# Cross attention on raw context tables, in a pipeline of five stages

## The diff under test

The context is no longer normalised. The mean is taken out by folding a centring matrix into the weights (`wka`, `wva`, and the folded query `qk`); the inverse deviation of a row is applied to the transposed softmax (`pt`), and the bias is multiplied by the deviation, which is put in as a 97th feature: by rows into the last column of `ytm` (`column`), by columns into the last row of a second, transposed table `yT` (`store_deviations`, three DMAs a quarter of the context). Since keys are then too large by the deviation, the floor of the key norm is no longer a constant: it is the squared deviation times 1e-16 (`cap`), written to memory and read back to all partitions. The chunk transposes of the loop go; key and score products read `yT`. Loads are cut in quarters and put into the loop; the loop has 20 steps. The latents are transposed in blocks of 128, which makes two matmuls of the last softmax transpose. The context stays in SBUF for the fourth block, which only sets its 97th feature to one again.

```diff
+def context_quarter(nc, S, dram, sp, k):
+    rows, cols = (B * NKC * (DC + 1) // QUARTERS, B * SC // QUARTERS)
+    sp.dma_start(S.ytm[:, k * rows:(k + 1) * rows], dram["y_tm"][:, k * rows:(k + 1) * rows]).then_inc(S.ytm_in[k], 16)
+    sp.dma_start(S.yT[0:DC, k * cols:(k + 1) * cols], dram["y_t"][0:DC, k * cols:(k + 1) * cols]).then_inc(S.yt_in[k], 16)
+def first_loads(nc, S, dram, sp, mask):
+    sp.dma_start(S.wts[:, 0:FIRST_WTS], dram["wts"][:, 0:FIRST_WTS]).then_inc(S.wts_in, 16)
+    sp.dma_start(S.const[:, FIRST_CONST:SECOND_CONST], ...).then_inc(S.const_rest_in, 16)
+    context_quarter(nc, S, dram, sp, 0)
...
+    context_quarter(nc, S, dram, sp, 1)
+def later_loads(nc, S, dram, sp, k):
+    if k == 0:
+        context_quarter(nc, S, dram, sp, 2)
+    elif k == 1:
+        context_quarter(nc, S, dram, sp, 3)
+        sp.dma_start(S.wts[:, FIRST_WTS:], dram["wts"][:, FIRST_WTS:]).then_inc(S.wts_rest_in, 16)
+    elif k == 2:
+        sp.dma_start(S.const[:, SECOND_CONST:], dram["const"][:, SECOND_CONST:]).then_inc(S.const_last_in, 16)
+    else:
+        sp.dma_start(S.wd[:, 0:4 * 2048], dram["wd"][:, 0:4 * 2048]).then_inc(S.wd_in, 16)
...
+        def deviations(act, k):
+            act.wait_ge(var_ready, k + 1)
+            nc.scalar.activation(of_group(dev, k), of_group(dev, k), ACT.Ln, scale=1.0 / DC, ...)
             act.wait_ge(dev_log, k + 1)
+            nc.scalar.activation(of_group(std, k), of_group(dev, k), ACT.Exp, scale=0.5).then_inc(std_ready, 1)
+            nc.scalar.activation(of_group(rstd, k), of_group(dev, k), ACT.Exp, scale=-0.5).then_inc(rstd_ready, 1)
...
+        def store_deviations(sp, k):
+            sp.wait_ge(std_saved, k + 1)
+            for c in range(NKC):
+                width = min(KC, SC - c * KC)
+                row = S.yT[DC:DA, k * GROUP_B * SC:(k + 1) * GROUP_B * SC].rearrange("o (b s) -> o b s", s=SC)
+                sp.dma_start(row[:, :, c * KC:c * KC + width], std_t[slice(c, GROUP, NKC), 0:width]).then_inc(std_in[k], 16)
+            sp.wait_ge(cap_saved, k + 1)
+            sp.dma_start(dram["caps"][k * GROUP:(k + 1) * GROUP, :], cap_t[:, :]).then_inc(cap_out, 16)
...
-                for n in range(GROUP):
-                    normalise(dve, n)
...
-                    nc.scalar.copy(raw[:, u, :], raw_ps[:, u % 2, :]).then_inc(raw_saved, 1)
...
+                        nc.tensor.matmul(QK[2 * h + k][0:DA, :], wkt[rows, :], qview[rows, h * B // 2:(h + 1) * B // 2, k, :],
+                                         start=True, stop=True).then_inc(qk_ready, 1)
...
-            LAGS = (("key0", 1), ("score", 3), ("untwist", 6), ("turn0", 0), ("key1", 1), ("norm", 2), ("max", 3), 
-                    ("turn", 4), ("turn1", 0), ("z", 5))
+            LAGS = (("key0", 0), ("score", 1), ("key1", 0), ("untwist", 4), ("turn", 2), ("z", 3), ("max", 1), ("norm", 0))
...
+            @block.sync
+            def _(sp):
+                for k in range(GROUPS):
+                    if k:
+                        store_deviations(sp, k)
+                    later_loads(nc, S, dram, sp, k)
+                    sp.wait_ge(cap_out, 16 * (k + 1))
+                    for m in (2 * k, 2 * k + 1):
+                        if m >= 2:
+                            sp.wait_ge(clip_ready, 2 * m - 2)
+                        for j in range(2):
+                            first = 4 * m + j
+                            rows = dram["caps"].rearrange("(b c) s -> b (c s)", c=NKC)[slice(first, first + 3, 2), 0:SC]
+                            sp.dma_start(cap[64 * j:64 * j + 64, 2 * (m % 2):2 * (m % 2) + 2, :],
+                                         rows.partition_broadcast(64)).then_inc(cap_in[m % 2], 16)
...
-                                mm = nc.tensor.transpose(x_ps[0:DC, c * KC:(c + 1) * KC], ctx_tm[:, b * NKC + c, 0:DC],
-                                                         C("ident")[0:KC, 0:KC])
...
+                            if b % GROUP_B == 0:
+                                pe.wait_ge(S.yt_in[b // GROUP_B], 16)
+                                pe.wait_ge(std_in[b // GROUP_B], 16 * NKC)
...
-                            nc.tensor.matmul(k_ps[b % 2][:, 0:SC], wkg[:, :], xh[:, b % 4, :],
+                            nc.tensor.matmul(k_ps[b % 2][:, 0:SC], wka[:, :], S.yT[0:DA, b * SC:(b + 1) * SC],
                                              start=True, stop=True).then_inc(k_ready, 1)
...
-                                nc.tensor.matmul(o[:, 0:SC], q, kraw[:, b % 6, :], start=True, stop=True)
+                                nc.tensor.matmul(o[:, 0:SC], qk[:, b, :, :].rearrange("c h q -> c (h q)"),
+                                                 S.yT[0:DA, b * SC:(b + 1) * SC], start=True, stop=True)
...
-                            nc.tensor.transpose(t_ps[0:NQ, 384:512], p[:, i % 2, SC:KEYS],
-                                                C("ident")).then_inc(t_ready, 1)
+                            for j in range(2):
+                                at = (2 * i + j) % BT * NQ
+                                mm = nc.tensor.matmul(t_ps[at:at + NQ, 384:512], p[:, i % 2, SC:KEYS], C("ident"),
+                                                      start=True, stop=True)
...
-                            nc.scalar.activation(kraw[:, b % 6, :], k_ps[b % 2][:, 0:SC], ACT.Identity,
-                                                 bias=bk[:, 0:1]).then_inc(kraw_ready, 1)
+                            nc.scalar.activation(ksq[:, b % 4, :], k_ps[b % 2][:, 0:SC], ACT.Square).then_inc(ksq_ready, 1)
...
-                            nc.gpsimd.tensor_tensor(ksq[:, b % 4, :], kraw[:, b % 6, :], kraw[:, b % 6, :],
-                                                    ALU.mult).then_inc(ksq_ready, 1)
...
-                            nc.vector.tensor_scalar(kinv[:, i % 2, 0:SC], m_ps[:, 0:SC], 1e-16, None,
+                            if i % 2 == 0:
+                                dve.wait_ge(cap_in[i // 2 % 2], 32 * (i // 4 + 1))
+                            nc.vector.tensor_tensor(kinv[:, i % 2, 0:SC], m_ps[:, 0:SC], cap[:, i % 4, :],
                                                     ALU.max).then_inc(clip_ready, 1)
...
+                        for chunk in islice(chunks, 3):
+                            statistics(chunk)
...
-                sp.dma_start(S.yT[0:DC, :], dram["y_t"][0:DC, :]).then_inc(S.yt_in, 16)
-                sp.dma_start(S.yT[DC:DC + 1, :], dram["y_t"][DC:DC + 1, :]).then_inc(S.yt_in, 16)
-                sp.dma_start(S.ytm[:, :], dram["y_tm"]).then_inc(S.ytm_in, 16)
+                sp.dma_start(S.yT[DC:DC + 1, :], dram["y_t"][DC:DC + 1, :]).then_inc(S.row_in, 16)
```

More of the change, by code:

```diff
@@ L91, in _ @@
             pool.wait_ge(S.const_in, 32)
[L94 to L99, removed]
+QUARTERS = 4
+def context_quarter(nc, S, dram, sp, k):
[4 more added lines that the diff above has]
+    sp.dma_start(S.wts[:, 0:FIRST_WTS], dram["wts"][:, 0:FIRST_WTS]).then_inc(S.wts_in, 16)
+    sp.dma_start(S.const[:, FIRST_CONST:SECOND_CONST], dram["const"][:, FIRST_CONST:SECOND_CONST]).then_inc(S.const_rest_in, 16)
+    context_quarter(nc, S, dram, sp, 0)
     for j in range(2):
[L101 removed]
+        sp.dma_start(mask[64 * j:64 * j + 64, :],
                      dram["mask"][j:j + 1, :].partition_broadcast(64)).then_inc(S.mask_in, 16)
[L103 to L104 removed]
+    context_quarter(nc, S, dram, sp, 1)
[9 more added lines that the diff above has]
+        sp.dma_start(S.wd[:, 0:4 * 2048], dram["wd"][:, 0:4 * 2048]).then_inc(S.wd_in, 16)
 def norm_stage(nc, S, name, src, dst, eps, feats=D, centre=None, mean=None, gain=None, shift=None,
[L108 removed]
+               tables=False, before=None, within=None, ready=None, banks=None, scale=1.0, twice=None, scratch=None):
     with ExitStack() as own:
@@ L242, in statistics, with of_group @@
+        std_in = [sem(f"std_in{k}") for k in range(GROUPS)]
+        def of_group(t, k):
+            return t[:, k * GROUP:(k + 1) * GROUP]
         def statistics(n):
-            nc.vector.bn_stats(stats[:, n, :], ctx_tm[:, n, 0:DC]).then_inc(stats_ready, 1)
+            nc.vector.bn_stats(stats[:, n % GROUP, :], ctx_tm[:, n, 0:DC]).then_inc(stats_ready, 1)
         def moments(dve, k):
@@ L268, in deviation @@
             act.wait_ge(dev_log, k + 1)
[L269 to L279, removed]
@@ new lines, in turn_deviations, with save_std @@
+        def turn_deviations(pe, k, bank):
+            pe.wait_ge(std_ready, k + 1)
+            if k:
+                pe.wait_ge(std_saved, k)
+                pe.wait_ge(cap_saved, k)
+            nc.tensor.transpose(bank[0:GROUP, 0:KC], of_group(std, k), C("ident")[0:KC, 0:KC]).then_inc(std_turned, 1)
+        def save_std(act, k, bank):
+            act.wait_ge(std_turned, k + 1)
+            if k:
+                act.wait_ge(std_in[k - 1], 16 * NKC)
+            nc.scalar.copy(std_t[:, :], bank[0:GROUP, 0:KC]).then_inc(std_saved, 1)
@@ new lines, in cross_stage @@
+        with ExitStack() as inner:
```

(230 more changed lines are left out.)

259 lines of the change are left out of this document (126 added, 133 removed), and 2 rows, old and new, of the table NEG.

## The program it belongs to

```python
xn = layernorm(ctx, ln_x_g, ln_x_b); ln = layernorm(latents, ln_l_g, ln_l_b)
q = ln @ Wq.T
kv = concat([xn @ Wkv.T, ln @ Wlkv.T], axis=1); k, v = split(kv)
qn = rmsnorm(q, qn_g) * SCALE;  kn = rmsnorm(k, kn_g)        # per head
attn = softmax(where(mask, qn @ kn.T, -max))                 # 257 + 32 keys
x = x + (attn @ v) @ Wo.T + bo
```

## The kernel as it stood

| what | value |
|---|---|
| median of 3 executions | 749.5 us (748.48 to 751.04) |
| the profiled execution | 745.17 us, span 743.3 us |
| busy over the span | PE 641.4 us, DVE 467.9, ACT 345.2, POOL 128.3 |
| queries' block, 20 to 41 us | PE 14.82 us, DVE 19.35, ACT 11.35, POOL 5.54 |
| loop, 60 to 100 us | PE 38.10 us, DVE 36.11, ACT 33.07, POOL 15.29 |
| loop, 100 to 120 us | PE 19.98 us, DVE 9.34, ACT 14.66, POOL 7.67 |
| third block, 300 to 370 us | PE 69.96 us at a clock of 1.00, 191 GB/s of DMA |

### Profiler output for the unedited kernel

The page is one execution under the profiler, slowest core; times in us unless marked ns, Lnnn a source line. Parts: engine busy times, 40 slices in busy tenths (PEclk is TensorE's granted clock), DMA queues, the critical chain, the costliest instruction groups (busy, mean ns, idle before and its releaser), DMA issues. The chain is left out here.

```text
span 743.3 us, 15898 instructions
## 1 busy us (share of the span) xinstructions
PE 641.4 (86%) x6117; PEld 373.7 (50%) x6117; DVE 467.9 (63%) x1147; ACT 345.2 (46%) x832; POOL 128.3 (17%) x241
## 2 busy tenths in 40 slices
PE   2779999788999767999999686597879999999996
PEld 1445665375767544444443342495335555555552
DVE  3978955236656424466466435754377888988992
ACT  2558875324555552322221326003464666666652
POOL 0223332002222111100000000480021212212210
PEclk9759999899999997999999998799998999999997
DMA  7930000030000000499100000003000000001000
GB/s 227 296 145 1 2 2 1 1 107 1 0 1 1 1 0 1 165 265 223 67 0 1 1 1 0 1 1 114 0 15 20 28 28 26 26 29 38 27 16 16
DMA packets 9356, 35.27 MB, mean 47 GB/s; under 512 B 2617, under 2 KB 3769, under 8 KB 8513
## 3 DMA queue, kind: packets, MB, share of 16 engines
q1 hardware_dynamic: 8098, 30.03, 13.6%
q0 software_dynamic: 1184, 4.23, 1.9%
HBM read 29.76 MB, written 0.56 MB: 41 GB/s over the span
## 5 line engine op out<-in xcount | busy, mean ns | idle before, releaser
L1847 POOL COPY vblk<-e5d_v 32x128 f32<-32x128 f32 x128 | 37.4, 292 | 180.3 <-ACT e5d_v L2100 128.1
L1218 ACT ACTIVATE f2b_sil<-f2b_g_ps 128x512 f32<-128x512 f32 x44 | 26.3, 597 | 80.3 <-PE f2b_u_ps L1196 80.3
L1263 DVE TENSOR_TENSOR f2b_hid<-f2b_sil,f2b_u_ps 128x512 f32<-128x512 f32 x44 | 30.1, 686 | 43.8 <-ACT f2b_sil L1218 43.7
L2135 ACT ACTIVATE e5d_p<-e5d_p 128x512 f32<-128x512 f32 x64 | 40.2, 628 | 20.0 <-DVE e5d_p L2155 20.0
L2151 DVE TENSOR_REDUCE e5d_nmax<-e5d_s_ps 128x16 f32<-128x512 f32 x64 | 44.3, 692 | 7.0 <-PE e5d_s_ps L2028 4.6
L1195 PE MATMUL f2b_g_ps<-h,wd 128*128 128x512 f32 x88 | 46.8, 614 | 1.1 <-DVE f2b_hid L1263 1.1
L1196 PE MATMUL f2b_u_ps<-h,wd 128*128 128x512 f32 x88 | 45.8, 603 | 0.0
L1210 PE MATMUL f2b_y_ps<-f2b_hid,wd 128*128 128x512 f32 x88 | 44.2, 597 | 1.7 <-DVE f2b_hid L1271 1.7
L2155 DVE TENSOR_TENSOR e5d_p<-e5d_s_ps,e5d_nmax 128x512 f32<-128x512 f32 x64 | 44.3, 692 | 2.2
L2028 PE MATMUL e5d_s_ps<-kblk,e5d_qt 64*32 64x256 f32 x1024 | 42.9, 392 | 1.2 <-DVE e5d_t_p L1106 1.2
L2061 PEld LDWEIGHTS e5d_t_o_ps<-vblk,e5d_pt 128*32 128x32 f32 x2048 | 23.2, 112 | 39.4 <-issue 30.3
(11 more groups left out here) (401 smaller groups left out, 1376.3 us busy)
## 6 DMA issues: line engine op xcount, KB each, us to landing
wd<-in_wd SPq DMA_DIRECT2D x1, 5120.0 KB, 35.2
wd<-in_ffn SPq DMA_DIRECT2D x11, 384.0 KB, 5.9
f2b_gate_bc<-gates POOLq DMA_DIRECT2D x8, 512.0 KB, 6.1
kblk<-e5d_kt SPq DMA_DIRECT2D x120, 32.0 KB, 1.9
ytm<-in_y_tm SPq DMA_DIRECT2D x1, 3492.0 KB, 40.6
yT<-in_y_t SPq DMA_DIRECT2D x1, 3084.0 KB
ytm<-in_y_tm SPq DMA_DIRECT2D x1, 2619.0 KB, 24.0
w<-in_qkvo SPq DMA_DIRECT2D x1, 2060.0 KB, 7.6
```

The lines of the kernel that those rows point to most:

```text
L1847: return engine(to, v_sb[b * NQ:(b + 1) * NQ, u % 2, :, j * NQ:(j + 1) * NQ] .rearrange("p t (g d) -> p t g d", g=4))
L2135: nc.scalar.activation(p[:, n % 2, :, :], p[:, n % 2, :, :], ACT.Exp, scale=DHS ** -0.5).then_inc(e_ready, 1)
```

## On the chip

New time over old: 1.0249, so slower.

The changed kernel takes 768.35 us (median of 4 executions, 763.75 to 772.48) against 748.99 us (746.84 to 751.04): ratio 1.0249, 95% interval 1.0211 to 1.0287, so slower by 2.5%. Executions of one kernel differ by up to 2.5% here, together with the granted clock of the whole run, and every ratio in this text compares the faster executions of either kernel, so that it can differ from the ratio of the medians. The profiled execution took 764.73 us, span 762.7 us (before 743.3).

What follows compares the result with a forecast made beforehand. The prediction took a VectorE and ScalarE chain to bound the kernel ahead of the loop, TensorE inside it. Minus 14 (earlier start), minus 2 (loop), plus 11 (floor waits) made 749.5 into 744.5 us, range 731 to 756.

Steps and rivals of the forecast that it cites:

- The queue works in order: Queue of the large loads: floors of the key norm return behind 1.7, 2.7 and 4.2 MB ahead of pairs 0, 4, 12.
- The waits cost 3, 3 and 6 us: In the loop, floors behind large loads cost about 3, 3 and 6 us, perhaps 1 us absorbed: plus 11 us.
- The prediction's own reading: Profile before the change: the second of two large loads issued next to each other landed 11 us after the first.
- the likeliest case: Whole kernel: 749.5 becomes 744.5 us, with waits at plus 11 us; chance of being faster 0.55.
- its way to the slower side: In the loop: each wait drops TensorE's clock; waits and slow steps come to 24 us, 757 us; slower had chance 0.30.
- The start of the loop comes 14 us earlier: Ahead of the loop: normalising, a barrier and copies go, so the first product moves from 42.17 to near 28 us.
- A ring of scale, mask, maximum and logarithm: In the loop: with exponential, about 4.1 us a step, 5.5 us in six steps where VectorE also takes twelve statistics.
- the 4.3 us forecast: TensorE's loop step: chunk transposes go (0.75 us), two matmuls replace one transpose (plus 0.25 us), 4.3 us instead of 4.8.
- the loop gains 2 us without the waits: In the loop: the ring limits the gain to about 2 us; without waits the whole kernel would take 733 us.
- The pipeline with fewer steps between a product and its use: In the loop: key norm one step ahead of scores; the experiments' rival makes this the limit, above 760 us, no chance given.

## Looking back

### Why the prediction was wrong

The forecast was 744.5 us, faster; the kernel took 768.35 us against 748.99 us. The main cause of the slowdown is the queue: the floors of the key norm, 128.5 KB a DMA, were issued behind the large loads of the same quarter of the context, on the same queue, and came only after them. VectorE waited 25.6 us for them, before pairs 0, 4 and 12 (10.1, 6.3 and 9.0 us; 0.2 us before pair 8, where only 676 KB stood ahead). With the floors issued ahead of the loads, and nothing else changed, all these waits went, the loop over the pairs fell from 115.6 to 89.9 us and the kernel was no longer slower than the one before (ratio 0.9877, interval 0.981 to 0.9944, against 1.0249, interval 1.0211 to 1.0287). The difference of the ratios, 0.037 of some 750 us, is about 28 us, and the intervals leave some 6 us either way; the traces of the loop give 25.7 us. That is the price of the order.

Point by point:

- *The queue works in order, and the floors of pairs 0, 4 and 12 wait behind the loads.* Right, with the right pairs named. The Trainium skill, page "DMA: Bandwidth & Descriptors", section "Queues, rings and completion order", says that each DMA engine takes the descriptors of one queue in the order of its ring; the runs agree, 10.1 us to landing behind the loads and 3.2 us ahead of them.
- *The waits cost 3, 3 and 6 us, 1 us absorbed: 11 us.* This is the step that failed: the term was mis-sized, 11 us against about 28 us. Two parts are missing. First, each wait was priced too low, without a working: VectorE waited 10.1, 6.3 and 9.0 us. The prediction's own reading, 5.2 MB in the 11 us between two landings, gives the estimate that 1.7, 2.7 and 4.2 MB take about 4, 6 and 9 us; it was near for pairs 4 and 12. The loads were also slower than that reading, which stands for some 470 GB/s: the DMA engines moved 185 GB/s on average from 30 to 42 us and 233 from 55 to 69 us, and the 2.7 MB ahead of pair 4 were issued from 55.1 us on, with the floors behind them there only at 68.7 us. Second, the clock was left out of the likeliest case: behind the waits of pairs 4 and 12 TensorE ran at half clock, and a step took 7.7 and 6.8 us instead of 4.14 us (at pair 0 it had been at half clock already). The prediction had this as its way to the slower side, waits and slow steps at 24 us and 757 us in all; it was the likely case, not the far one. With TensorE fed with unused matmuls through the waits, which still came to 27.3 us, the kernel took 757.86 us, and the step behind pair 12 took 4.14 us; but the loop of that run was only 3.3 us shorter, so how much of the 28 us is clock is not settled.
- *The start of the loop comes 14 us earlier.* 11.7 us were measured (42.17 to 30.49 us); right in kind. Part of what is missing lies in the folded query: TensorE waits 1.42 us for the latent keys before its last products.
- *A ring of scale, mask, maximum and logarithm holds the step at 5.5 us where VectorE also takes statistics.* Wrong in the main: a step with twelve statistics took 4.14 us (57.26 to 61.40 us), with TensorE gapless, so TensorE stayed the limit and its step was shorter than the 4.3 us forecast. The ring shows only where two such steps follow each other: behind them TensorE waited 0.80 us for ScalarE's exponential (before 95.59 us).
- *So the loop gains 2 us without the waits, and the whole takes 733 us.* Right in the numbers, by luck, since the reason is wrong. With constant floors and a constant 97th row no wait for a DMA is left in the loop, and it took 87.3 us against 89.8 us before; the kernel came to a ratio of 0.9794 (0.9748 to 0.9839), 734 us of 749. Its late steps save 0.64 us each (4.78 to 4.14 us), but its first ones run at half clock: TensorE was busy 28.40 of 30 us from 30 to 60 us, at a clock of 0.55, where the loop before had 19 us at 0.56.
- *The pipeline with fewer steps between a product and its use.* That it is too tight as such is ruled out by the kernel with the floors issued first, which keeps it.

What stays open: the stages behind the loop, with nearly the same work, took 611.3 us before, 616.6 us after the change, 620.8 us with the floors first and 611.0 us with constant floors and a constant row. These differences go with the granted clock (from 300 to 400 us behind the loop's end 0.88 before, 0.86 after, 0.79 with the floors first, 0.88 with the constants) and were not traced to the change. Also open is whether a second queue for the floors would have done as well as the order.

### What to carry to other kernels

A small transfer that the critical chain needs soon should not be issued behind a large one on the same queue; here that cost some 28 us of 768. List, for each wait on a DMA, the bytes that stand ahead of it, and issue what is due first. Price such a wait with the clock that follows it, since TensorE came back at half speed behind two of the three waits here (at the third it was there already), and count it into the likeliest case. Loads that are moved from an idle stretch into a busy loop were not free here: what stood behind them in the queue was waited for.

### What the runs showed of the hardware

A short gap can be enough for the clock to fall. In the changed kernel, before pair 12, TensorE stood 1.85 us, and the matmuls behind took 1.13 us where the same ones had taken 0.66 us at 98.78:

```profile
98.78 0.66 PE L579 MATMUL c0b_s<-yT,c_qk 97*64 97x257 f32 x4
...
104.21 0.80 PE L563 MATMUL c0b_k<-yT,c_wka 97*128 97x257 f32 x2 [1.85 <-issue]
104.94 1.13 PE L579 MATMUL c0b_s<-yT,c_qk 97*64 97x257 f32 x4
```

The length of the gap alone does not tell. With the floors issued first a gap of 1.85 us at the same place was followed by full clock for over a microsecond (0.67 us for the key products at 91.87) and only then by half clock; with TensorE fed, a gap of 2.46 us before pair 0 was followed by full clock (0.65 us for the products at 43.38).

And the clock need not rise soon: with constant floors and a constant 97th row TensorE had a granted clock of 0.55 from 30 to 60 us while it was busy for 28.40 us of them; with the floors issued first it was 0.74 in the same 30 us, with TensorE busy for 27.77 us. The runs do not show why.

One row more can make a load slow: quarters of the transposed table with 97 rows instead of 96 moved at some 27 GB/s (in the changed kernel, with 96 rows, the slices from 32 to 41 us show 137 to 372 GB/s), and the kernel took 802.44 us. With the 97th row as a load of its own and the quarters at 96 rows, it took 737.15 us. The Trainium skill, page "DMA: Bandwidth & Descriptors", section "Why a DMA increments its semaphore by 16 and not by 1", says that a DMA is split over the largest number of engines, up to 16, that divides the size of the slowest dimension on both of its sides; 97 is prime, so by this rule one engine carries such a load. The runs agree with that as far as the rate tells: the loads of the kernel before reached 437 GB/s in their best slices, and a sixteenth of that is 27 GB/s.
